# Four layer norms: the variance from a squaring activation with a row sum, in place of the statistics operations

**Trace summary.** One profiled execution on the slowest core, in us unless ns is written; L12 is line 12 of the kernel. 1 busy time (PEld: TensorE's weight loads), 2 busy tenths in 40 slices (PEclk: granted clock), 3 DMA queues, 4 the chain that ended last, 5 costly groups with the idle time before them and its releaser, 6 DMA issues.

```text
span 334.3 us, 4678 instructions; the slowest of 8 cores (331.1 to 334.3 us)
## 1 busy us (share of the span) xinstructions
PE 299.1 (89%) x1614; PEld 247.3 (74%) x1614; DVE 257.9 (77%) x448; ACT 201.8 (60%) x408; POOL 43.2 (13%) x38
## 2 busy tenths in 40 slices
PE   1499999999999788989999988989899989987995
PEld 0378888878888676877888877779887657945883
DVE  3568668988798979899998768684786587984893
ACT  1678577689964364656977971545787446301670
POOL 0000111111301132234443100000013010000000
PEclk9999999999999985999999999999999999999999
DMA  6999999998379714739986552654655623200000
GB/s 174 321 322 322 349 334 350 337 312 286 142 259 300 286 76 158 252 143 324 334 298 248 191 175 97 202 185 155 234 179 199 253 93 125 97 0 0 3 0 31
DMA packets 11111, 68.10 MB, mean 204 GB/s; under 512 B 1360, under 2 KB 1744, under 8 KB 4048
## 3 DMA queue, kind: packets, MB, share of 16 engines
q1 hardware_dynamic: 11088, 67.81, 59.7%
HBM read 67.54 MB, written 0.26 MB: 203 GB/s over the span
## 4 chain that ended last, share of the span: by engine, by line
PE 57%; DVE 21%; ACT 11%; issue 5%; DMA 3%; POOL 2%; SPq 0%; ACTq 0%; DVEq 0%; POOLq 0%
PE bank_q L590 18%; PE bank_o L590 16%; DVE split L1146 6%; PE bank_s L590 5%; ACT prob L1024 4%; PE bank_v L739 3%; DMA gates_sb<-in_gates 3%; PE bank_s L718 3%; ACT split L955 3%; DVE bias L1268 2%; PE bank_p L727 2%; ACT OT L955 1%; POOL qn L1491 1%; DVE x_sb L1140 1%; POOL prob L1507 1%
## 5 line engine op out<-in xcount | busy, mean ns | idle before, releaser
L1146 DVE TENSOR_TENSOR split<-raw,split 128x1024 fp32r<-128x1024 f32 (+3 forms) x130 | 149.3, 1182 | 18.7 <-ACT split L955 18.3
L955 ACT ACTIVATE split<-raw 128x1024 fp32r<-128x1024 f32 (+3 forms) x130 | 123.6, 1001 | 14.5 <-PE bank_o L590 7.8
L590 PE MATMUL bank_q<-split,zT 128*128 128x512 f32 (+2 forms) x312 | 80.3, 408 | 6.0 <-ACT split L955 2.1
L590 PEld LDWEIGHTS bank_q<-split,zT 128*128 128x128 f32 x312 | 59.1, 197 | 19.9 <-ACT zT L955 3.1
L590 PE MATMUL bank_o<-split,OT 128*128 128x512 f32 (+1 forms) x240 | 60.9, 403 | 0.8 <-ACT OT L955 0.8
L590 PEld LDWEIGHTS bank_o<-split,OT 128*128 128x128 f32 (+1 forms) x240 | 44.0, 189 | 10.7 <-issue 1.2
L1507 POOL TENSOR_TENSOR prob<-prob,sinv 128x512 f32<-128x512 f32 (+1 forms) x20 | 18.3, 914 | 173.8 <-DVE sinv L1277 173.8
L1024 ACT ACTIVATE prob<-bank_s,bias 128x128 f32<-128x128 f32 (+1 forms) x80 | 26.6, 346 | 21.1 <-DVE bias L1268 20.9
L1491 POOL TENSOR_TENSOR qn<-rotary 128x512 f32<-128x512 f32 x9 | 19.2, 2137 | 27.7 <-DVE rotary L1231 25.4
L739 PE MATMUL bank_v<-PT,V 128*128 128x256 f32 (+1 forms) x80 | 20.7, 381 | 1.4 <-DVE OT L1284 1.4
L718 PE MATMUL bank_s<-KT,QT 128*128 128x128 f32 (+2 forms) x160 | 20.7, 272 | 0.0
(11 more groups left out here) (195 smaller groups left out, 352.7 us busy)
## 6 DMA issues: line engine op xcount, KB each, us to landing
raw<-in_weights SPq DMA_DIRECT2D x54, 1024.0 KB, 7.8
raw<-in_weights SPq DMA_DIRECT2D x7, 768.0 KB, 4.7
inv<-in_ffn SPq DMA_DIRECT2D x1, 1152.0 KB, 23.5
four<-in_fourier SPq DMA_DIRECT2D x1, 896.0 KB, 9.5
rope_sb<-in_rope SPq DMA_DIRECT2D x1, 512.0 KB, 20.4
raw<-in_weights SPq DMA_DIRECT2D x1, 512.0 KB, 4.3
raw<-in_weights SPq DMA_DIRECT2D x1, 384.0 KB, 4.1
route_sb<-in_route SPq DMA_DIRECT2D x1, 324.0 KB, 7.9
```

The source lines that it names most:

```text
L590: mm = pe.matmul(out, lhs[i][a], rhs[i][b], start=first and i == a == b == 0, stop=last and i == len(lhs) - 1 and (a, b) == passes[2][:2])
L955: act.activation(dst, src, ACT.Copy, **scaled).then_inc(act_done, one(step, event))
L1146: dve.tensor_tensor(w[:, 1, half(i, h)], raw[i % RAW_SLOTS][:, half(i, h)], f(w[:, 0, half(i, h)]), ALU.subtract).then_inc(dve_done, one(s ...
```

**Old kernel.**

- time, median of 3 runs: 336.53 us (336.41 to 336.57)
- span of the profiled execution (core 6, the slowest): 334.3 us
- spans of the other seven cores in it: 331.1 to 331.8 us
- TensorE busy (matmul): 299.1 us, 89%
- VectorE busy: 257.9 us, 77%
- ScalarE busy: 201.8 us, 60%
- GpSimd busy: 43.2 us, 13%
- chain that ended last: TensorE, VectorE, ScalarE: 57%, 21%, 11%
- the eight statistics operations (L1162), each: 0.69 us
- the eight aggregations of them (L1163), each: 0.18 us

**Reference program.**

```python
def _layernorm(x, axis=-1, eps=1e-05):
    m = jnp.mean(x, axis=axis, keepdims=True)
    v = jnp.var(x, axis=axis, keepdims=True)
    return (x - m) / jnp.sqrt(v + eps)

x = x + tanh(g_xattn[0]) * L0_xattn(_layernorm(x), ctx, ...)     # norm a0
x = x + tanh(g_ffn[0])   * L0_ffn(_layernorm(x), ...)            # norm f0, quantized
x = x + tanh(g_xattn[1]) * L1_xattn(_layernorm(x), ctx, ...)     # norm a1, rotary
x = x + tanh(g_ffn[1])   * L1_ffn(_layernorm(x), ...)            # norm f1, mixture of low-rank experts
x = x + tanh(g_xattn[2]) * L2_xattn(_layernorm(x), ctx, ...)     # norm a2
x = x + tanh(g_ffn[2])   * L2_ffn(_layernorm(x), ...)            # norm f2, router with top 2
x = x + tanh(g_xattn[3]) * L3_xattn(_layernorm(x), ctx, ...)     # norm a3, autocorrelation
x = x + tanh(g_ffn[3])   * L3_ffn(_layernorm(x), ...)            # norm f3, gated
```

**Modification.** In the four norms ScalarE computes the square of (row sum - 512 x) over the 512 channels, with the sum of the squares as a by-product (into column 17 of `ln`). VectorE keeps the centring, waits for that sum and goes on with the same seven operations, with the constants fitted to it. ScalarE writes the squares themselves to a buffer that nobody reads. GpSimd's addition of the bias to x (layer 2's feed-forward) waits for the square and for the centring in place of the statistics. The step list is as it was, and on ScalarE the square takes the place of `LN` in it. The other four norms keep the statistics operations.

```diff
     if kind == "LN":
         root = ["half", "guess", "a", "y", "t", "q", "r"]
-        return dict(dve=["z", "stats", "moments"] + root + CENTRED[step[1]] if step[1] in CENTRED else ["stats", "moments"] + root + ["z"])
+        if step[1] in CENTRED:
+            return dict(act=["square"], dve=["z"] + root + CENTRED[step[1]])
+        return dict(dve=["stats", "moments"] + root + ["z"])
...
+            def norm(step):
+                if step[1] not in CENTRED:
+                    return
+                act.wait_ge(dve_done, at("dve", X_FROM[step[1]], "x"))
+                act.activation((y0 if step[1] == ("a", 1) else turned[0])[:, :], x[:, :], ACT.Square, bias=ln[:, 16:17], scale=-float(D), accum_out=ln[:, 17:18]
+                               ).then_inc(act_done, one(step, "square"))
...
-            run("act", dict(HI=split_hi, ...
+            run("act", dict(LN=norm, HI=split_hi, ...
...
                 if tag in CENTRED:
 
                     dve.tensor_scalar(zn[:, :], x[:, :], float(D), row_sum, ALU.mult, ALU.subtract).then_inc(dve_done, one(step, "z"))
-                then(step, "stats", dve.bn_stats(ln[:, 0:6], x[:, :]))
-                then(step, "moments", dve.bn_aggr(ln[:, 6:8], ln[:, 0:6]))
-                square = float(D) ** 2 if tag in CENTRED else 1.0
-                then(step, "half", dve.tensor_scalar(ln[:, 8:9], ln[:, 7:8], EPS, -0.5 * square, ALU.add, ALU.mult))
+                    dve.wait_ge(act_done, at("act", step, "square"))
+                    then(step, "half", dve.tensor_scalar(ln[:, 8:9], ln[:, 17:18], -0.5 / D, -0.5 * EPS * float(D) ** 2, ALU.mult, ALU.add))
+                else:
+                    then(step, "stats", dve.bn_stats(ln[:, 0:6], x[:, :]))
+                    then(step, "moments", dve.bn_aggr(ln[:, 6:8], ln[:, 0:6]))
+                    then(step, "half", dve.tensor_scalar(ln[:, 8:9], ln[:, 7:8], EPS, -0.5, ALU.add, ALU.mult))
...
-                pool.wait_ge(dve_done, at("dve", ("LN", ("f", 2)), "stats"))
+                pool.wait_ge(act_done, at("act", ("LN", ("f", 2)), "square"))
+                pool.wait_ge(dve_done, at("dve", ("LN", ("f", 2)), "z"))
                 pool.tensor_tensor(x[:, :], x[:, :], bias2[:, 0:D], ALU.add).then_inc(pool_done, one(step, "x"))
```

More of the change, by code:

```diff
@@ L520, in counter @@
             return one
+        X_FROM = {("f", 0): ("OUT", 0), ("a", 1): ("DOWN0",), ("f", 1): ("OUT", 1), ("a", 2): ("ADD1",), ("f", 2): ("OUT", 2),
+                  ("a", 3): ("ADD2",), ("f", 3): ("RESULT3",)}
         block = ctx.enter_context(nc.Block())
@@ L1121, in h_turn3 @@
                 copy(hv3[0:rows, 0, m * GATE3:m * GATE3 + n], bank[("t", "p")[m % 2]][0:rows, 0:n], step, "hi")
-            run("act", dict(HI=split_hi, TURN=turn, SPREAD=spread, GATES=gate_tanh, KEYS=keys, KTURN=keys_turn, VALUES=values, QUERIES=queries,
+            def norm(step):
[4 more added lines that the diff above has]
+                               ).then_inc(act_done, one(step, "square"))
+            run("act", dict(LN=norm, HI=split_hi, TURN=turn, SPREAD=spread, GATES=gate_tanh, KEYS=keys, KTURN=keys_turn, VALUES=values, QUERIES=queries,
                             SCORES=exp, PTURN=probs_turn, PV=probs_values, QTURN0=quants_turn, QTURN=queries_turn, GATE0=gate0,
@@ L1147, in split_lo @@
                                   ).then_inc(dve_done, one(step, "lo"))
-            X_FROM = {("f", 0): ("OUT", 0), ("a", 1): ("DOWN0",), ("f", 1): ("OUT", 1), ("a", 2): ("ADD1",), ("f", 2): ("OUT", 2),
-                      ("a", 3): ("ADD2",), ("f", 3): ("RESULT3",)}
             def norm(step):
```

**Predicted.** It took the path through VectorE, TensorE's transposes, ScalarE's copies and VectorE's remainder to bound the four norms, with no other matrix work ready. Terms -0.9 + 1.8 + 0.8 = +1.7 us gave 338.2 us, range 337.0 to 339.3.

**Outcome.** Run time went up by 1.4%.

The changed kernel takes 341.11 us (339.65 to 341.70, 4 runs) against 336.47 us (336.13 to 336.57) for the kernel before: ratio 1.0138, 95% interval 1.0120 to 1.0157. It is slower, as forecast, but by 4.6 us and not by 1.7. Executions in which one die of the chip stood at a lower clock and took several per cent longer are left out of all times and ratios here.

The account below looks back on a forecast made before the run.

Parts of the forecast that it names:

- The square and its read take about 0.85 us on an idle ScalarE and the root chain starts 0.45 us sooner: Feed-forward norms of layers 1 and 3: ScalarE idle, root chain 0.45 us sooner in each, together minus 0.9 us.
- In layer 2's feed-forward norm the square queues behind two copies on ScalarE: Norm before layer 2's feed-forward: square ends near 271.6, remainder starts near 273.2 not 271.41, plus 1.8 us to the router.
- No term for TensorE's clock: TensorE behind the waits in layer 2's feed-forward norm: the prediction named no clock loss and gave it no size.
- Layer 1's attention norm costs 0.8 us: Norm before layer 1's attention: zT copies about 0.45 us later, VectorE's chain 1.2 us later, estimated plus 0.8 us.
- The sum: All four changed norms together: -0.9 + 1.8 + 0.8 = +1.7 us, giving 338.2 us.

**Why the prediction had the direction right and the size wrong.**

The main cause of the measured 4.6 us is the norm ahead of layer 2's feed-forward. With its statistics operations put back and the other three norms left on the square, the kernel took 1.0013 times (0.9994 to 1.0032) and, in another series, 0.9994 times (0.9979 to 1.0010) the time of the kernel before, against 1.0138 and 1.0133 for the whole change. Its stretch, from one residual add to the next, went from 11.28 us to between 14.2 and 15.7 us.

- *The square and its read take about 0.85 us on an idle ScalarE and the root chain starts 0.45 us sooner.* Right. The activation shows 0.71 to 0.73 and the read 0.18 to 0.19 us, and in the last norm the root chain starts 0.85 us after the centring and not 1.33; the feed-forwards of layers 1 and 3 became 0.5 us shorter each, on all cores and in every run that had the square there. With only these two changed the kernel took 0.9988 times (0.9971 to 1.0005) the time before.
- *In layer 2's feed-forward norm the square queues behind two copies on ScalarE, VectorE waits for it, and the remainder of the turned tokens comes 1.8 us later, all on the path.* The mechanism was right, the term mis-sized: this is the step that failed. The 1.8 us put down for it measured 3.5 us in the mean of the cores (2.9 to 4.4 us), in two parts, lateness and clock. The lateness first: the remainder came 2.5 us later (6.31 and not 3.81 us after the centring). The square ended where it was forecast, and its end plus the chain of 1.73 us is 273.3, which makes 1.9 and not 1.8 us. But the 1.73 us were taken from the last norm, and here the root chain takes 2.34 us, because one tiny operation in it takes 1.01 us in place of 0.22: GpSimd adds a bias to x in a pass of 1.27 us that runs from 273.03 to 274.30 us, and VectorE's operation, begun at 273.30, ends at 274.31. The kernel before had the same beat (0.81 us, ended with GpSimd's pass at 270.1), but there ScalarE's copies ended last and hid it. The change moved GpSimd's start too, since the addition waits for the square, so both came late together. The cause is shown: with an idle square added to the kernel before, GpSimd's pass started only at 268.35, behind the chain, and the same operation, at 266.00, took 0.22 us on every core. The 0.8 us between 1.01 and 0.22 are thus, as an estimate, a third of the 2.5 us; no run kept the square for this norm and moved GpSimd's pass away from it. The Trainium skill, SBUF — State Buffer, in "Who interferes with whom", has it that a VectorE instruction with two SBUF inputs contends with a GpSimd instruction that reads SBUF and that whoever issued first blocks the other fully; the two ends within 0.01 us of each other agree, the operation having two such inputs.
- *No term for TensorE's clock.* This is the other part of the same step. TensorE idled 1.27 and then 2.06 us there, and its granted clock went to 0.50, the lower level of 1.2 GHz, for some of the matmuls behind. On core 3 eight of 512 columns took 3.71 us and not 2.08 us. With 12 identity matmuls that nobody reads put into just these waits the clock stayed at 1.00 and the stretch took 13.77 us (to within 0.01) on every core, in place of 14.80 us in the mean and 15.7 us on the slowest, and the whole kernel's ratio was 1.0080 (1.0055 to 1.0106). So of the stretch's 3.5 us in the mean, 2.5 are lateness and 1.0 is clock; on the core that lost most 1.9 us are clock. The forecast had put this at nothing, without a reason. The Trainium skill, TensorE: Matmul & The Clock Gate, in "HAM oscillation — how this bites in real kernels", tells of waits for a DMA that send the array back to half rate so that the next work starts cold. The loss behind the wait is of that kind, but each of the two waits here is shorter than the ones it tells of; between them TensorE worked only 0.67 us.
- *Layer 1's attention norm costs 0.8 us, as the square stands behind a weight split there and ahead of the copies of the turned tokens.* It costs 1.1 us: the kernels with and without the square in this norm, otherwise the same, differ by 1.04 us, and that layer's stretch by 1.09 us. The copies came 0.3 us later in the mean of the cores and not 0.45. VectorE's root chain, forecast 1.2 us later, came 0.8 us later in the mean: it starts 2.43 to 2.88 us after the centring, by core, and not 1.79. The remainder came later by the same 0.8 us, the first VectorE operation behind TensorE's next product by 1.0 us. So the chain's lateness came out in full, and 0.2 to 0.3 us more was lost behind it. Where that went stays open. A part may be clock: between 125 and 134 us the granted clock was 0.50 to 0.76 on the cores of the kernel with this square, and 0.62 to 0.82 without it.
- *The sum.* With the measured terms it is 1.1 - 0.5 - 0.5 + 3.5 = 3.6 us in the mean of the cores, and about 4.5 us with the 4.4 us of the core that lost most in layer 2. The time is that of the slowest core, which is the main reason why 4.6 us were timed and not 3.6: where the changed kernel and the kernel before were timed in one series, the cores' spans differed by 3.8 us in the mean and by 4.5 us on the slowest core. With the clock held the sum is 1.1 - 1.0 + 2.5 = 2.6 us, and the ratio of 1.0080 in a series at 341.06 us is 2.7 us.

A lower granted clock between 22 and 38 us, which only the trace after had shown, is not part of the change: the unchanged kernel, traced in a slower series on another chip, has 0.82 to 0.87 there and took 340.82 us. The two traces that were compared first differed by 1.1 us in the stretch ahead of every changed instruction. Which part of the last few tenths is this state of the chip and which the choice of the slowest core stays open.

**What to carry to other kernels.**

An operation moved to an idle-looking engine costs its place in that engine's queue: here a pass of 0.7 us saved 0.5 us where the queue was empty and cost 2.5 us of lateness where weight splits and two copies stood in it (0.8 us of it, by estimate, from GpSimd's pass), while the engine that gave it away stood still. Price small chains at their own place and not at a sister's, and ask which third engine the change restarts at the same moment: here an addition on GpSimd that nothing in the chain needed lengthened one operation of it from 0.22 to 1.01 us. Where a late result opens a gap on TensorE of a few microseconds, add a term for what the clock takes from the matmuls behind it, and take the worst core for it.

**What the runs showed of the hardware.**

- A GpSimd addition over 128x512 (1.27 us) held up a VectorE operation on a single column with two inputs in SBUF until it was done: 1.01 or 0.81 us with GpSimd's pass beside it and 0.22 us without. Operations with one input within the same pass kept their 0.15 us (269.12 us in the kernel before).
- Under the same program, cores differ in how much of the work behind one and the same wait meets the lower clock: layer 2's stretch was 14.19 us on two cores and 15.72 us on another, with the same two waits of TensorE, 1.27 and 2.06 us. Windows of 16 us over it in the kernel after, core 0 and core 3, in this order:

```profile
268.00:284.00 16.00, 12.17 (x66) 9.73 (x65) 11.07 (x37) 6.71 (x12) 1.27 (x1) 0.89 0.19 68
...
268.00:284.00 16.00, 12.67 (x44) 9.03 (x43) 8.82 (x28) 6.91 (x13) 1.27 (x1) 0.79 0.22 70
```

- A third granted clock beside 1.00 and 0.50 appeared: 0.81 in stretches of 10 to 14 us while all eight cores ran dense matmuls, in the slower series also in the kernel before (on core 0 0.87 on average between 22 and 38 us, 0.93 between 38 and 104 us). The same kernel took 335.55 and 336.33 us in two series on one chip and 341.06 us on another. The Trainium skill, TensorE: Matmul & The Clock Gate, in "Seeing it yourself", tells of a peak-current limiter that takes a die to 13/16 of the clock under dense matmuls on several of its cores; 13/16 is 0.81, so the trace agrees on the level. It did not stay there as long as the matmuls went on: the changed kernel's core 3 was back at 1.00 from 40 us, with TensorE busy for 65.4 of the 66 us up to 104 us. Only a ratio within one series says something of a change of 1%.
- A pass of squares with a row sum over 128x512 takes ScalarE 0.71 to 0.73 us and 0.18 to 0.19 us for the read, but in a full queue the next instruction starts 0.70 us after it did (272.09 to 272.79 us).
